# Attention: all sixteen heads in one pass, denominators by a separate product with ones, division and hand-over transposed

## The edit

All sixteen heads of a query tile are treated together, in one straight sequence of periods (a period is one key tile of one query tile) over all four batches, with no loop. A period has four score matmuls, four value matmuls in the four column tiles, and four matmuls with a 128x32 tile of ones in the four column tiles of another bank, so that each denominator stands in 32 rows beside its values. VectorE takes the reciprocal of the whole 128x512 bank and multiplies the copied output with it in the transposed layout; it is stored transposed and is the stationary operand of the output projection as loaded. A unit of maxima is one bank instead of two, of 512, 256 or 128 keys of one, two or four heads; three banks go round, and units are spread over the periods. Scores go round three banks. ScalarE negates the shift and rounds the weights; SyncE loads keys and weights. The wo rows are loaded in another order to fit.

```diff
-    SPLIT = 1584
+    SPLIT = 792
-    attn_dram = dram("attn_dram", (N, HID), f32)
+    attn_dram = dram("attn_dram", (P, HG, N), f32)
...
+        UN = H // HG
+        TILES = B * QT
+        QC = 2
+        SBANKS, MBANKS, OUT, DEN = 3, 3, 6, 7
+        MB = 8
+        most = lambda p: 6 if p < 40 else 4 + p % 2
+        periods = [(g, j) for g in range(TILES) for j in range(tile(g) + 1)]
+        def chunks_of_keys(g):
+            out, k, keys = [], 0, tile(g) * P + P
+            while k < keys:
+                w = max(w for w in (CH, CH // 2, P) if w <= keys - k)
+                out.append((k, w, CH // w))
+                k += w
+            return out
+        units = [(g, c, k, w, h, n) for g in range(TILES) for c, (k, w, n) in enumerate(chunks_of_keys(g))
+                 for h in range(0, H, n)]
+        for p in reversed(range(NP)):
+            while left and len(of_period[p]) < most(p) and units[left - 1][0] >= 2 and p <= last[units[left - 1][0] - 2]:
+                left -= 1
+                of_period[p].insert(0, left)
...
 tensor:
+                def maxima(m):
+                    g, c, k, w, h, n = units[m]
...
+                    if m >= MBANKS:
+                        pe.wait_ge(s_read, m - MBANKS + 1)
...
+                def values(p):
+                    g, j = periods[p]
+                    if j == 0 and g >= 1:
+                        pe.wait_ge(s_oc, g)
+                    pe.wait_ge(s_ex, item[("scores", p, UN - 1)] + 1)
+                    for u in range(UN):
+                        mm = nc.tensor.matmul(psum[u * D:(u + 1) * D, OUT, :], vs[batch(g) % 2][:, j, :],
+                                              probs[:, p % RING, u, :], start=(j == 0), stop=(j == tile(g)))
+                    mm.then_inc(s_pv, 1)
+                def sum_up(p):
+                    g, j = periods[p]
+                    if j == 0 and g >= 1:
+                        pe.wait_ge(s_norm, g)
+                    for u in range(UN):
+                        mm = nc.tensor.matmul(psum[u * D:(u + 1) * D, DEN, :], ones[:, :], probs[:, p % RING, u, :],
+                                              start=(j == 0), stop=(j == tile(g)))
+                    mm.then_inc(s_den, 1)
...
+                for p in range(NP + 1):
+                    if p < NP:
+                        g, j = periods[p]
+                        todo = list(of_period[p])
+                        for u in range(UN):
+                            if u == UN // 2 and j == 0 and g + 1 < TILES:
+                                shift(g + 1)
+                            scores(p, u)
+                            for m in todo[len(todo) * u // UN:len(todo) * (u + 1) // UN]:
+                                maxima(m)
+                    if 0 < p <= NP:
+                        values(p - 1)
+                    if p in sums_in:
+                        sum_up(sums_in[p])
 vector:
+                def largest(m):
+                    g, c, k, w, h, n = units[m]
+                    dve.wait_ge(s_mx, m + 1)
+                    nc.vector.reduce_max(mparts[:, g % MB, h:h + n, c],
+                                         psum[:, max_bank(m), :].rearrange("p (h w) -> p h w", w=w), axis=AX.X
+                                         ).then_inc(s_read, 1)
...
+                def normalise(g):
+                    dve.wait_ge(s_den, sums_done[g])
+                    nc.vector.reciprocal(rden[:, :], psum[:, DEN, :]).then_inc(s_rden, 1)
+                    dve.wait_ge(s_rden, g + 1)
+                    dve.wait_ge(s_oc, g + 1)
+                    if g >= 2:
+                        dve.wait_ge(s_at[g % 2], 16 * (g // 2))
+                    nc.vector.tensor_tensor(attn[:, g % 2, :, :].rearrange("p h n -> p (h n)"), o_t[:, g % 2, :],
+                                            rden[:, :], ALU.mult).then_inc(s_norm, 1)
+                for m in range(left):
+                    largest(m)
+                for p in range(NP + 4):
+                    for g in range(TILES):
+                        if last[g] + 2 == p:
+                            normalise(g)
+                    for m in of_period[p] if p < NP else []:
+                        largest(m)
 post_attention, tensor (turn_attention and ScalarE's copy_attention are removed):
+                def project(t, i, r):
+                    pe.wait_ge(s_ld[r], 32 * i + 32)
                     pe.wait_ge(s_y, t + 2)
-                    for k in range(KC):
-                        mm = nc.tensor.matmul(psum[:, 1, :], att[:, r, k, :], wo[:, k, :],
-                                              start=(k == 0), stop=(k == KC - 1))
+                    for k in range(HG):
+                        mm = nc.tensor.matmul(psum[:, 1, :], at[:, r, k, :], wo[:, k, :],
+                                              start=(k == 0), stop=(k == HG - 1))
```

More of the change, by code:

```diff
@@ L298, in attention @@
[L298 to L327, removed]
+        UN = H // HG
+        TILES = B * QT
+        batch = lambda g: g // QT
+        tile = lambda g: g % QT
+        QC = 2
+        CQ = QC * P
+        CHUNKS = TILES // QC
+        SLOTS = 4
+        column = lambda g: g % QC * P
@@ new lines, in attention @@
+        RING = 4
+        SBANKS, MBANKS, OUT, DEN = 3, 3, 6, 7
+        PARTS = 5
+        MB = 8
+        most = lambda p: 6 if p < 40 else 4 + p % 2
+        periods = [(g, j) for g in range(TILES) for j in range(tile(g) + 1)]
+        NP = len(periods)
+        first = [periods.index((g, 0)) for g in range(TILES)]
+        last = [first[g] + tile(g) for g in range(TILES)]
+        def chunks_of_keys(g):
[5 more added lines that the diff above has]
+            return out
@@ new lines, in attention @@
+        units = [(g, c, k, w, h, n) for g in range(TILES) for c, (k, w, n) in enumerate(chunks_of_keys(g))
+                 for h in range(0, H, n)]
+        NU_ = len(units)
+        of_period = [[] for _ in range(NP)]
+        left = NU_
+        for p in reversed(range(NP)):
+            while left and len(of_period[p]) < most(p) and units[left - 1][0] >= 2 and p <= last[units[left - 1][0] - 2]:
+                left -= 1
+                of_period[p].insert(0, left)
+        for p in range(NP):
+            for m in of_period[p]:
+                g = units[m][0]
+                assert periods[p][0] + MB > g and (g // QC < SLOTS or p > last[(g // QC - SLOTS) * QC + QC - 1] + 2)
@@ new lines, in attention @@
+        last_unit = {u[0]: m for m, u in enumerate(units)}
+        items = [("shift", 0)]
+        for p, (g, j) in enumerate(periods):
+            items += [("scores", p, u) for u in range(UN // 2)]
+            items += [("shift", g + 1)] if j == 0 and g + 1 < TILES else []
+            items += [("scores", p, u) for u in range(UN // 2, UN)]
+        item = {e: n for n, e in enumerate(items)}
+        sums_in = {p + 1: p for p in range(NP)}
+        sums_done = {g: last[g] + 1 for g in range(TILES)}
@@ L329, in attention @@
+        piece_at = {}
+        for p, (g, j) in enumerate(periods):
+            if (j == 2 and tile(g) >= QT - 11) or (j == 8 and tile(g) >= QT - 5):
+                piece_at[p] = len(piece_at)
+        assert len(piece_at) == NSPLIT
         with ExitStack() as st:
-            qs = [sb(st, f"qs{r}", [SR + 1, U * HG, CH], f32r) for r in range(SLOTS)]
+            qs = [sb(st, f"qs{r}", [SR + 1, H, CQ], f32r) for r in range(SLOTS)]
             ks = [sb(st, f"ks{r}", [SR + 1, T], f32r) for r in range(2)]
-            vs = [sb(st, f"vs{r}", [P, QT, VW]) for r in range(2)]
@@ L333, in attention @@
-            probs = sb(st, "probs", [P, RING, U, HG * P])
+            vs = [sb(st, f"vs{r}", [P, QT, D]) for r in range(2)]
+            ones = sb(st, "ones", [P, D])
+            probs = sb(st, "probs", [P, RING, UN, HG * P])
             o_t = sb(st, "o_t", [P, 2, HG * P])
[L335 to L338, removed]
@@ L381, in round_ @@
[L381 to L396, removed]
@@ new lines, in _ @@
+                pool.memset(ones[:, :], 1.0).then_inc(s_ones, 1)
+                for c in range(SLOTS):
+                    load_queries(pool, c)
+                for p, (g, j) in enumerate(periods):
+                    if p == last[g] and g % QC == QC - 1 and g // QC + SLOTS < CHUNKS:
+                        pool.wait_ge(s_it, item[("scores", p, UN - 1)] + 1)
+                        load_queries(pool, g // QC + SLOTS)
+                    if p - 3 in piece_at:
+                        rest_of_weights(piece_at[p - 3])
@@ L407, in _, with load_keys @@
             @block.sync
             def _(sp):
[L409 to L418, removed]
-                            sp.wait_ge(s_read, i * NA + n + 3)
-                            sp.dma_start(attn_dram[ds(i * T + tile(Q) * P, P), pair(Q) * U * P:(pair(Q) + 1) * U * P],
-                                         attn[:, Q % 2, :, :, :].rearrange("p u h d -> p (u h d)")
-                                         ).then_inc(s_at[Q % 2], 16)
```

(182 more changed lines are left out.)

246 lines of the change are left out of this document (58 added, 188 removed).

## The computation

```python
# x: (4, 2048, 512) f32; 16 heads of D = 32 share one k and one v
q = apply_rope((x @ Wq.T).reshape(b, t, 16, 32).transpose(0, 2, 1, 3))
k = apply_rope((x @ Wk.T)[:, None])
v = (x @ Wv.T)[:, None]
scores = einsum('bhqd,bokd->bhqk', q, k) * 32 ** -0.5     # causal mask: -inf
probs = softmax(scores, axis=-1)
attn = einsum('bhqk,bokd->bhqd', probs, v).transpose(0, 2, 1, 3).reshape(b, t, 512)
x = layernorm(x + attn @ Wo.T)
x = layernorm(x + moe(x))       # shared expert + 8 experts, 2 per token; not changed but for the size of a piece
```

## Where the time went without the edit

| | |
|---|---|
| time, median of 3 (lowest to highest) | 5679.33 us (5676.33 to 5680.46) |
| the profiled execution: its time, span in the profile | 5679.25 us, 5677.6 us |
| PE (TensorE matmul) busy | 4956.7 us, 87% |
| DVE (VectorE) busy | 2418.1 us, 43% |
| ACT (ScalarE) busy | 1826.5 us, 32% |
| POOL (GpSimd) busy | 725.3 us, 13% |
| maxima from PSUM by DVE (L544), 1152 times | 1332.6 us busy, 1166 ns each |
| exponentials by ACT (L516), 2176 times | 1181.9 us busy, 594 ns each |
| value matmuls (L485), 8704 instructions | 1158.6 us busy, 605 ns each |

### Profiler output for the unedited kernel

The page is one execution under the profiler, slowest core; times in us unless marked ns, Lnnn a source line. Parts: engine busy times, 40 slices in busy tenths (PEclk is TensorE's granted clock), DMA queues, the critical chain, the costliest instruction groups (busy, mean ns, idle before and its releaser), DMA issues. The chain is left out here.

```text
span 5677.6 us, 85716 instructions
## 1 busy us (share of the span) xinstructions
PE 4956.7 (87%) x26352; PEld 3036.7 (53%) x26469; DVE 2418.1 (43%) x3466; ACT 1826.5 (32%) x3382; POOL 725.3 (13%) x862
## 2 busy tenths in 40 slices
PE   6869999899998999899998996888899999999420
PEld 5644444344444444344444665777688878888410
DVE  3336654465545654466543444222222212222067
ACT  1214455344553455344553221111122222222100
POOL 0001001100011100110000004400011111111045
PEclk9879999899998999899999998999999999999765
DMA  4442112311123111321113443222221122111468
GB/s 164 171 134 65 34 33 73 106 48 38 54 66 93 47 33 43 105 66 34 33 41 107 153 144 135 80 78 78 92 78 59 58 96 100 59 59 59 185 215 269
DMA packets 201397, 509.05 MB, mean 90 GB/s; under 512 B 29162, under 2 KB 49515, under 8 KB 198075
## 3 DMA queue, kind: packets, MB, share of 16 engines
q0 software_dynamic: 59488, 225.17, 13.6%
q1 hardware_dynamic: 132450, 263.93, 13.2%
q10 hardware_dynamic: 9216, 16.78, 0.8%
HBM read 311.49 MB, written 193.77 MB: 89 GB/s over the span
## 5 line engine op out<-in xcount | busy, mean ns | idle before, releaser
L544 DVE TENSOR_REDUCE mparts<-psum 128x2 f32<-128x1024 f32 (+3 forms) x1152 | 1332.6, 1166 | 1070.3 <-PE psum L444 622.4
L516 ACT ACTIVATE probs<-psum 128x512 f32<-128x512 f32 x2176 | 1181.9, 594 | 1445.0 <-PE psum L470 1142.1
L485 PE MATMUL psum<-probs,vs 128*32 128x512 f32 x8704 | 1158.6, 605 | 0.0
L787 PE MATMUL psum<-wbuf,e_xh 128*128 (+1 forms) x3200 | 944.0, 376 | 108.4 <-issue 104.4
L470 PE MATMUL psum<-qs,ks 97*128 97x512 f32 x2176 | 836.9, 463 | 25.7 <-DMA qs<-mrow 25.6
L470 PEld LDWEIGHTS psum<-qs,ks 97*128 97x128 f32 x2176 | 338.8, 190 | 931.2 <-ACT probs L516 690.5
L444 PE MATMUL psum<-ks,qs 96*128 96x512 f32 (+3 forms) x2560 | 749.9, 388 | 60.0 <-DMA qs<-q_dram 31.5
L787 PEld LDWEIGHTS psum<-wbuf,e_xh 128*128 128x128 f32 x3200 | 597.3, 191 | 185.9 <-issue 137.3
L787 PE MATMUL psum<-wbuf,e_xl 128*128 (+1 forms) x1600 | 591.6, 370 | 0.0
L444 PEld LDWEIGHTS psum<-ks,qs 96*128 96x128 f32 x2560 | 468.4, 197 | 155.0 <-DMA qs<-q_dram 31.6
L802 PE MATMUL psum<-wbuf,e_hh 112*128 (+1 forms) x1600 | 515.3, 403 | 3.0 <-DVE e_hl L879 3.0
(11 more groups left out here) (161 smaller groups left out, 4059.8 us busy)
## 6 DMA issues: line engine op xcount, KB each, us to landing
wbuf<-w_dram SPq DMA_DIRECT2D x18, 2816.0 KB, 14.7
qs<-q_dram POOLq DMA_DIRECT2D x96, 512.0 KB, 7.2
r_dram<-y SPq DMA_DIRECT2D x136, 256.0 KB, 2.0
raw<-in_w_all POOLq DMA_DIRECT2D x32, 792.0 KB, 10.8
w_dram<-whi POOLq DMA_DIRECT2D x32, 792.0 KB, 3.7
w_dram<-wlo POOLq DMA_DIRECT2D x32, 792.0 KB, 5.4
xt<-in_x_t POOLq DMA_DIRECT2D x16, 1024.0 KB, 7.2
q_dram<-qhi SPq DMA_DIRECT2D x64, 256.0 KB, 2.1
```

Source lines behind the costliest of these rows:

```text
L485: mm = nc.tensor.matmul(psum[row:row + D, out_bank(Q), :], vs[pair(Q)][:, j, part * D:(part + 1) * D], probs[:, n % RING, u, :], start=(j ...
L516: nc.scalar.activation(probs[:, n % RING, u, :], psum[:, score_bank(u), :], ACT.Exp, scale=SCALE).then_inc(s_ex, 1)
L544: nc.vector.reduce_max(out, psum[:, bank:bank + 2, 0:m * w].rearrange("p h (u w) -> p h u w", w=w), axis=AX.X).then_inc(s_read, 1)
L787: mm = nc.tensor.matmul(psum[:, bank, 0:F], a[:, k, :], w(P, part, col + k * F, F), start=(k == 0 and n == 0), stop=(k == KC - 1 and n == 2))
```

## Measured

The kernel now needs 1.5% more time.

The changed kernel takes 5761.59 us (median of 4 runs, 5760.03 to 5764.11), against 5678.44 us before in the same comparison: a ratio of 1.0147, 95% interval 1.0129 to 1.0164, so 83 us slower. The span of the profiled execution is 5758.3 us, 80.7 us longer than before.

| stretch, us | before | after | difference |
|---|---|---|---|
| start of the span to the first value matmul | 404.3 | 461.8 | +57.5 |
| first to last value matmul (after: last matmul with ones) | 2635.3 | 2701.9 | +66.6 |
| from there to the last matmul of the output projection | 359.5 | 318.1 | -41.4 |
| the rest | 2278.5 | 2276.5 | -2.0 |

What follows compares the result with a forecast made beforehand. TensorE was taken to bound the attention, VectorE and ScalarE having slack. From 5679 us, gains of 215 us and 128 us given back to the reciprocal's stalls made 5592 us, range 5490 to 5670 us.

Steps and rivals of the forecast that it cites:

- the reciprocal's stall: At each of 64 tiles, TensorE fills three banks of maxima, then waits about 2 us for VectorE: 128 us given back.
- Work taken from TensorE: In the attention, transposes, masks, shifts and batch boundaries leave TensorE or shrink: gains of about 215 us.
- the four parts: TensorE's gains: output transposes about 105 us net, masks and shifts together 25 us, batch boundaries 85 us.
- The work of values and denominators stays the same: TensorE's main product keeps its cost: 8704 instructions and some 1159 us before and after.
- The wide reciprocal: On VectorE, 128x512 instead of 128x8 takes about 3 us; with the multiply, VectorE leaves its maxima for nearly 4 us.
- the way to the slower side: Reciprocal over 5 us, or stalls lowering the clock every tile: TensorE loses over 4 us a tile, about 5720 us; slower 0.11.

## Review

### Why the prediction was wrong

The forecast was 5592 us, 1.5% faster; the kernel became 1.5% slower, at 5761.59 us. The main cause is the wide reciprocal: with a plain copy in its place the kernel took 5536.99 us, 2.5% less than before. The second is the loads of keys on SyncE's queue: with those alone put back on GpSimd's queue it took 5687.61 us. With the keys put back and the reciprocal cut in four it took 5486.41 us, 3.3% below the kernel before. Two steps of the forecast failed: it priced the reciprocal's stall as waiting alone, with nothing for the lower clock after it (95.6 us), and it put the move of the keys to SyncE's queue at nothing (57.5 us at the start).

- **Work taken from TensorE: about right.** The forecast counted 215 us for transposes, masks, shifts and batch boundaries. With a plain copy for the reciprocal the stretch of value matmuls fell from 2635.3 to 2485.6 us, by 149.7 us, and in the changed kernel the part after it fell by 41.4 us: 191 us in all. Two gaps of 20 us from the loads of keys still stand in that stretch; without them it would be up to 231 us, by an estimate that takes the gaps off whole. How it splits among the four parts was not measured.
- **The work of values and denominators stays the same: right.** 4352 instructions each, 8704 together as before. Their busy time is 1222.5 instead of 1158.6 us because part of them ran at the lower clock; with the copy in place of the reciprocal it is 584.8 + 569.8 = 1154.6 us.
- **The wide reciprocal: right in mechanism, the term mis-sized.** It was put at about 3 us from the durations of one and eight columns, and took 3.36 us. TensorE's waiting was forecast as 2 us at each of 64 tiles, 128 us; with the copy 121.6 us of waiting vanished, or 132.5 us without the long gaps that the loads of keys make in both. That sum is right partly by luck: there are 49 gaps of some 3 us (146 us together), not 64 of 2 us. In one of them VectorE was away for 4.0 us, TensorE stood after 1.8 us and not 2.5 us, and the first reduction then took 0.69 us and not 0.58 us. What the forecast left out of the likeliest case is the clock: after a gap of 2.97 us the granted clock averaged 0.66 over the next 4.35 us, where it had been 1.00, and eight matmuls with ones took 1.95 us instead of 1.04 us. Over the attention TensorE's busy time for the same matmuls was 95.6 us longer than with the copy, and the whole cost of the reciprocal 216 us instead of 128 us. The forecast named a falling clock only as the way to the slower side, with a time of 5720 us. The Trainium skill, "TensorE: Matmul & The Clock Gate", section "What's actually happening", says that "the default state is throttled, and activity releases the throttle"; the two clocks around this gap agree.
- **VectorE's total work was not the problem.** With the same reciprocals in four pieces at 48 of the 64 tiles, each piece ahead of the maxima of another period, VectorE was busy 1611 us in the attention as with the wide ones, and the kernel took 5548.24 us. With the keys back on GpSimd's queue in both, the pieces took it from 5687.61 to 5486.41 us, by 201 us.
- **The start of the attention: a missing step.** The forecast counted nothing for loading keys and values by SyncE instead of GpSimd. The first value matmul came at 461.8 instead of 404.3 us, 57.5 us late; with these loads on GpSimd's queue again it came at 403.1 us. TensorE got the first keys at 419.0 instead of 373.2 us, and the row of maxima for the first score, which goes through SyncE's queue too, stood behind the second batch's loads. The next loads of keys blocked the queue again in mid-attention: SyncE's queue after such a load, then VectorE and TensorE, each in order of time,

```profile
1191.89 6.81 SPq L403 DMA_DIRECT2D vs<-v_dram  x1
1198.75 15.20 SPq L412 DMA_DIRECT2D attn_dram<-attn  x2
1216.17 12.95 SPq L407 DMA_DIRECT2D qs<-mrow  x1
```

```profile
1233.23 0.69 DVE L601 TENSOR_TENSOR attn<-o_t,rden 128x512 f32<-128x512 f32 x1 [11.14 <-DMA attn_dram<-attn]
```

```profile
1234.57 1.39 PE L487 MATMUL psum<-ks,qs 96*128 96x512 f32 x2 [14.09 <-DVE mparts L586]
```

show stores of outputs in issue for 15.2 us. VectorE's multiply waited 11.1 us for one of them, to reuse its buffer, and TensorE stood for 14.1 us before 1234.6 us; at a second place, before 1916.5 us, it stood for 15.2 us. With the keys on GpSimd's queue neither gap is there. Making the other queries wait for the keys, with the keys left on SyncE's queue, did not help (5761.02 us). Keys on SyncE's queue but behind the first row were not tried, so how much of the start is the queue and how much the order stays open.

With each term put at its measured size the sum is 5592 + 24 (work, 191 instead of 215) + 88 (reciprocal, 216 instead of 128) + 57.5 (start) - 2 (the rest) = 5759.5 us, against 5761.59 us measured. It must come out near, since the terms are the differences of the stretches; only the split of the attention into work and reciprocal rests on the run with the copy, and the two long gaps lie in the work.

### What to carry to other kernels

When an engine with much slack gets one long instruction, compare that instruction with the buffer between it and the busy engine, not with its idle share: here TensorE had filled three banks after some 2 us, an absence of 4 us starved it for some 3 us at 49 places, and the same work in pieces of 0.94 us at 48 of the 64 tiles won back 201 us. Price the gap with what follows it: TensorE's busy time, at the lower clock, was 95.6 us longer beside 121.6 us of waiting. When a transfer moves to another engine's queue, look at what small, urgent transfers already go through that queue, and in the first tile at how long each load takes there. More time between a transfer and its user can hide the delay: with the multiply three periods later stores were still in issue for 15.6 us, but VectorE waited only 0.2 us for them.

### What the runs showed of the hardware

VectorE's reciprocal has a steep price by column. From the runs: 164 ns for 1 column, 200 ns for 8, 942 ns for 128, 3358 ns for 512; between the last two that is (3358 - 942) / 384 = 6.3 ns a column, where a multiply of 512 columns took 692 ns in all. (The 128 columns were read from SBUF, the 512 from PSUM; 512 read from SBUF took 3353 ns.)

The same keys land at very different speeds by queue. Windows of the kernel after while it waits for keys and values issued by SyncE (the last two numbers: the mean busy share of the 16 DMA engines, and GB/s):

```profile
373.00:390.00 17.00, 0.00 (x0) 0.00 (x0) 0.00 (x0) 0.00 (x0) 0.00 (x0) 0.50 1.03 210
390.00:405.00 15.00, 0.00 (x0) 0.00 (x0) 0.00 (x0) 0.00 (x0) 0.00 (x0) 0.50 0.09 31
405.00:419.00 14.00, 0.01 (x1) 0.04 (x1) 0.00 (x0) 0.00 (x0) 0.00 (x0) 0.50 0.06 26
```

Up to 390 us the queries of GpSimd's queue fill all engines. After that 0.06 to 0.09 of the 16 engines is busy, 1.0 to 1.4 engines, at 26 to 31 GB/s, while keys and values are still missing. At that rate an estimate for 776 KB, the size of one load of keys, is 776 KB / 26 GB/s = 30 us; issued by GpSimd, the same loads landed in 10.6 us (median of four), the two at the start, among the queries, in 17.7 us (median). The Trainium skill, "DMA: Bandwidth & Descriptors", section "Why a DMA increments its semaphore by 16 and not by 1", says that a load is split over the largest number of engines up to 16 that divides the slowest dimension of both sides. The tile of keys has 97 partitions, a prime, and the share of one engine in 16 agrees. That the 97th row is the reason was not tried on its own (96 rows and one row as two loads on SyncE's queue), so it stays an inference from the share.
